# Quantised cross-attention product with a routed low-rank layer: the first tile's last products in other banks, the low part of b computed later, and reordered instruction lists

**Profiler page.** The page is one execution under the profiler, slowest core; times in us unless marked ns, Lnnn a source line. Parts: engine busy times, 40 slices in busy tenths (PEclk is TensorE's granted clock), DMA queues, the critical chain, the costliest instruction groups (busy, mean ns, idle before and its releaser), DMA issues.

```text
span 78.1 us, 1532 instructions
## 1 busy us (share of the span) xinstructions
PE 70.1 (90%) x449; PEld 44.1 (57%) x449; DVE 58.5 (75%) x221; ACT 58.2 (75%) x101; POOL 58.7 (75%) x83
## 2 busy tenths in 40 slices
PE   4999868799989999989999999999999999998800
PEld 1334323254535698877944455576486897894600
DVE  4478997879839959999999699989893995435330
ACT  4993999999378995899999979894954179434320
POOL 6972768583889799899898899688997606993900
PEclk9999999999999999999999999999999999999999
DMA  0799999999999999997516094698797689866265
GB/s 0 197 322 418 413 424 409 420 413 405 411 414 409 405 405 413 411 411 296 134 34 269 0 190 79 70 172 169 141 132 134 134 191 403 346 266 266 106 248 196
DMA packets 17096, 20.85 MB, mean 267 GB/s; under 512 B 12352, under 2 KB 12352, under 8 KB 17088
## 3 DMA queue, kind: packets, MB, share of 16 engines
q1 hardware_dynamic: 16944, 20.75, 79.2%
q10 hardware_dynamic: 144, 0.00, 0.1%
HBM read 13.67 MB, written 4.19 MB: 229 GB/s over the span
## 4 chain that ended last, share of the span: by engine, by line
PE 46%; DMA 21%; SPq 14%; DVE 11%; issue 2%; ACT 1%; ACTq 0%
DMA x_all<-in_x_dram 21%; PE bank L923 18%; SPq L201 9%; PE bank L1017 5%; PE bank L1005 5%; PE bank L1045 5%; PE bank L1047 4%; PE bank L1046 4%; SPq L198 3%; DVE x_all L694 3%; PE bank L1024 2%; DVE stats L649 2%; PE bank L1030 1%; PE bank L984 1%; DVE bank L749 1%
## 5 line engine op out<-in xcount | busy, mean ns | idle before, releaser
L923 PE MATMUL bank<-q,a1T 128*128 128x512 f16 x128 | 31.6, 379 | 1.1 <-POOL q L308 0.6
L308 POOL TENSOR_SCALAR q<-ctx_f,fixed,given 128x1024 uint8<-128x1024 f32 x16 | 19.1, 1202 | 5.1 <-DMA ctx_f<-in_ctx_dram 4.8
L923 PEld LDWEIGHTS bank<-q,a1T 128*128 128x128 f16 x128 | 11.6, 98 | 13.5 <-issue 2.7
L649 DVE BATCH_NORM_STATS2 stats<-x_all 128x6 f32<-128x512 f32 x16 | 10.6, 685 | 3.0 <-DMA x_all<-in_x_dram 3.0
L694 DVE SCALAR_TENSOR_TENSOR x_all<-bank,fixed,x_all 128x512 f32<-128x512 f32 x16 | 11.6, 741 | 1.4 <-PE bank L923 1.4
L348 POOL TENSOR_TENSOR x_all<-ctx_f,x_all 128x512 f32<-128x512 f32 x6 | 7.6, 1277 | 4.9 <-ACT ctx_f L522 4.7
L483 ACT ACTIVATE unread<-x_all,ln 128x1024 bf16<-128x1024 f32 x8 | 9.1, 1143 | 1.4 <-DVE ln L703 1.4
L1068 PE MATMUL bank<-warm 128*128 128x512 f16 x26 | 8.6, 494 | 1.2 <-DVE warm L777 1.2
L443 ACT ACTIVATE q<-x_all,shift,scale 128x512 uint8<-128x512 f32 x10 | 7.8, 810 | 1.9 <-DVE shift L673 1.1
L344 POOL TENSOR_TENSOR ctx_f<-bT,ctx_f 128x1024 f16<-128x1024 f32 x4 | 8.6, 2142 | 0.8 <-ACT ctx_f L514 0.6
L1005 PE MATMUL bank<-wT,x2T 128*128 128x136 f32 x64 | 8.7, 280 | 0.0
(11 more groups left out here) (124 smaller groups left out, 131.1 us busy)
## 6 DMA issues: line engine op xcount, KB each, us to landing
ctx_f<-in_ctx_dram SPq DMA_DIRECT2D x16, 512.0 KB, 14.5
x_all<-in_x_dram SPq DMA_DIRECT2D x7, 512.0 KB, 11.8
out_dram<-x_all SPq DMA_DIRECT2D x6, 512.0 KB, 3.3
out_dram<-x_all SPq DMA_DIRECT2D x4, 256.0 KB, 2.2
wT<-in_down_dram SPq DMA_DIRECT2D x1, 544.0 KB, 15.5
x_all<-in_x_dram SPq DMA_DIRECT2D x2, 256.0 KB, 3.7
bT<-in_up_dram SPq DMA_DIRECT2D x1, 512.0 KB, 16.9
ctx_f<-ctx_f SPq DMA_TRANSPOSE x8, 3.1
```

The source lines that it names most:

```text
L308: ts(low_bytes(q2[:, k, :]), ctx_f[:, n, :], r_s2, g_z2, ALU.mult, ALU.add).then_inc(q2_ready, 1)
L649: mark(nc.vector.bn_stats(stats[:, 6 * h:6 * h + 6], x_half(t, h)))
L923: return nc.tensor.matmul(banks[MAIN[t][h]][:, :], a1T[:, t, k, :], q2[:, k, H * h:H * h + H], start=(k == 0), stop=(k == K - 1))
```

**Old kernel.**

| | before |
|---|---|
| median of 3 executions | 79.93 us (79.88 to 80.06) |
| profiled execution, its own time | 79.89 us |
| span in its trace | 78.1 us |
| TensorE matmul busy | 70.1 us (90%) |
| VectorE busy | 58.5 us (75%) |
| ScalarE busy | 58.2 us (75%) |
| GpSimd busy | 58.7 us (75%) |
| data moved by DMA | 20.85 MB, mean 267 GB/s |

**Task.**

```python
def fake_quant(x, scale, zp):                  # to the integers 0..255 and back
    q = jnp.clip(jnp.round(x / scale + zp), 0, 255)
    return (q - zp) * scale

def reference(x, ctx, s1, z1, s2, z2, route_w, A, Bw):
    # x (2, 512, 1024), ctx (2, 1024, 1024), float32
    x = x + fake_quant(layernorm(x), s1, z1) @ fake_quant(ctx, s2, z2)
    n = layernorm(x)
    logits = n @ route_w.T                     # 8 experts
    v, i = top_k(logits, 1)
    weight = one_hot(i, 8) * v
    h = einsum("bsd,erd->bser", n, A)          # rank 16 for each expert
    return x + einsum("bser,eor->bso", weight[..., None] * h, Bw)
```

**Modification.** Banks, one GpSimd step and the order of every list.

Tile 0's last products go into banks 2 and 3, as those of tiles 1 to 6, in place of 0 and 1. They now wait for the reading of the logits that lay in banks 2 and 3, and those of tile 1 wait for `finish(0)`. The low part of b moves on GpSimd from before the second context's first block to behind its last. The lists of loads and of each engine's instructions are reordered, TensorE's so that `lora(0)` stands behind seven blocks of tile 4 and most of tile 5. The buffers of the split tiles, which lie in freed context blocks, are assigned anew, with a wait that fits.

```diff
+        SPLIT_AT = (0, 1, 2, 3, K)
+        SPLIT_T_AT = (4, 5, 6, 7, K + 1)
...
-        LORA = [(0, 1)] + [(2, 3)] * 6 + [(4, 5)]
+        LORA = [(2, 3)] * 7 + [(4, 5)]
...
             load_ctx(0, 0)
+            load_x(2)
             load_ctx(0, 1)
-            load_x(2)
...
-            load_x(4)
             load_ctx(0, 6)
             load_ctx(0, 7)
-            load_x(5)
+            load_x(4)
             load_w()
             load_b()
+            load_x(5)
             load_ctx(1, 0)
             load_x(6)
-            load_x(7)
...
             load_ctx(1, 6)
+            load_x(7)
             load_ctx(1, 7)
             transpose_a1(5)
-            store(0)
...
             transpose_a1(7)
+            store(0)
...
-            low_part_of_b()
             quantise_ctx(1, 0)
...
             quantise_ctx(1, 7)
+            low_part_of_b()
             newton(7)
...
             copy_x2T(2, 1)
+            quantise(5)
             root(6)
+            evict_a1T(4)
             centre(5)
...
             pick(3)
-            finish(2, 0)
             join(7, 0)
             split_variance2(6)
+            finish(1, 1)
...
-                    pe.wait_ge(x2T_ready, 2 + h + 1)
+                    pe.wait_ge(lo_ready, h + 1)
                 elif t == T - 1:
 
                     pe.wait_ge(joined, 2 * (t - 1) + h + 1)
-                elif t >= 2:
+                else:
                     pe.wait_ge((taken if t - 1 in ADD_ON_POOL else res_ready)[t - 1], h + 1)
...
             transpose_a1(1, 0)
             block_product(0, 1)
+            transpose_a1(1, 1)
             block_product(1, 0)
-            transpose_a1(1, 1)
+            block_product(1, 1)
             block_product(0, 2)
             block_product(0, 3)
-            block_product(1, 1)
...
+            transpose_a1(4, 1)
             block_product(3, 7)
+            logits(1, 1)
+            block_product(4, 0)
             transpose_wh(0)
-            transpose_x2(2, 1)
-            logits(1, 1)
-            transpose_a1(4, 0)
-            lora(0, 0)
+            block_product(4, 1)
             logits(2, 0)
-            transpose_a1(4, 1)
+            block_product(4, 2)
             logits(2, 1)
-            lora(0, 1)
-            block_product(4, 0)
+            block_product(4, 3)
             transpose_wh(1)
-            block_product(4, 1)
-            block_product(4, 2)
+            block_product(4, 4)
             block_product(5, 0)
...
             block_product(5, 4)
-            lora(1, 0)
+            transpose_wh(2)
             block_product(5, 5)
+            lora(0, 0)
             block_product(5, 6)
             block_product(5, 7)
+            lora(0, 1)
+            half_product(6, 0, 0)
+            lora(1, 0)
...
+            lora(1, 1)
             half_product(6, 1, 1)
             lora(2, 0)
             logits_low(3)
-            lora(2, 1)
             half_product(7, 0, 0)
             half_product(7, 0, 1)
+            logits_high(4)
+            half_product(7, 1, 0)
             transpose_wh(3)
-            half_product(7, 1, 0)
+            half_product(7, 1, 1)
+            lora(2, 1)
```

More of the change, by code:

```diff
@@ L41, in build @@
     WHOLE = tuple(t for t in range(T) if t not in SPLIT)
-    LOW_ON_POOL = (3, 4, 5, 6)
+    LOW_ON_POOL = SPLIT
     ADD_ON_POOL = (4, 5, 6)
@@ L125, in last_half @@
             return ctx_f[:, K + t, H * h:H * h + H]
+        SPLIT_AT = (0, 1, 2, 3, K)
+        SPLIT_T_AT = (4, 5, 6, 7, K + 1)
         def x2_split(t):
-            return ctx_f[:, SPLIT.index(t), :].bitcast(F16)
+            return ctx_f[:, SPLIT_AT[SPLIT.index(t)], :].bitcast(F16)
         def x2_split_T(t):
-            return ctx_f[:, len(SPLIT) + SPLIT.index(t), :].bitcast(F16).rearrange("p (k m) -> p k m", m=P)
+            return ctx_f[:, SPLIT_T_AT[SPLIT.index(t)], :].bitcast(F16).rearrange("p (k m) -> p k m", m=P)
         banks = [bank(f"bank{i}", [P, H], F32) for i in range(8)]
@@ L384, in _ @@
             quantise_ctx(0, 3)
-            take_offset(1)
             quantise_ctx(0, 4)
@@ L389, in _ @@
             quantise_ctx(0, 7)
+            take_offset(1)
+            fold_w()
             newton(4)
-            take_offset(2)
-            fold_w()
-            low_part_of_b()
[L394 to L399, removed]
+            quantise_ctx(1, 0)
+            quantise_ctx(1, 1)
+            quantise_ctx(1, 2)
+            newton(5)
+            quantise_ctx(1, 3)
+            take_offset(2)
             quantise_ctx(1, 4)
@@ L403, in _ @@
             quantise_ctx(1, 6)
+            take_offset(3)
             quantise_ctx(1, 7)
+            low_part_of_b()
             newton(7)
             scale_x2(3)
+            low_part_of_x2(3)
+            scale_x2(4)
             take_offset(4)
-            low_part_of_x2(3)
             take_offset(5)
-            scale_x2(4)
-            take_offset(6)
             low_part_of_x2(4)
@@ L414, in _ @@
             low_part_of_x2(5)
-            take_offset(7)
             scale_x2(6)
+            take_offset(6)
             low_part_of_x2(6)
@@ L419, in _ @@
             add(4, 1)
+            take_offset(7)
             add(5, 0)
@@ L510, in high_part_of_x2 @@
                 act.wait_ge(scale2_ready, SPLIT.index(t) + 1)
-                if t == SPLIT[0]:
-                    act.wait_ge(q2_ready, K)
+                act.wait_ge(q2_ready, max(K, SPLIT_T_AT[SPLIT.index(t)] + 1))
                 nc.scalar.activation(x2_split(t)[:, 0:D], x_all[:, t, :], ACT.Identity,
@@ L553, in _ @@
             row_sum(0)
+            evict_a1T(0)
             quantise_half(1, 0)
-            evict_a1T(0)
             quantise_half(1, 1)
@@ L562, in _ @@
             root(3)
+            evict_a1T(2)
             row_sum(2)
-            evict_a1T(2)
             quantise_half(3, 0)
             quantise_half(3, 1)
+            row_sum(3)
             evict_a1T(3)
+            square_w()
             root(4)
-            row_sum(3)
+            high_part_of_b()
+            copy_x2T(0, 0)
+            square(0)
+            copy_x2T(0, 1)
+            square(1)
             quantise_half(4, 0)
[L571 to L574, removed]
+            copy_x2T(1, 0)
+            sums_of_w()
+            copy_x2T(1, 1)
             root(5)
-            square(0)
-            sums_of_w()
+            copy_x2T(2, 0)
             quantise_half(4, 1)
-            copy_x2T(1, 0)
+            copy_x2T(2, 1)
+            quantise(5)
             root(6)
[L581 to L586, removed]
+            evict_a1T(4)
             centre(5)
             square(2)
-            evict_a1T(4)
+            copy_whT(0)
+            quantise(6)
             square(3)
+            centre(6)
+            root2(3)
+            copy_whT(1)
             high_part_of_w()
-            copy_whT(1)
-            root2(3)
-            quantise(6)
             root(7)
-            centre(6)
             high_part_of_x2(3)
@@ L600, in _ @@
             quantise(7)
-            copy_whT(2)
             root2(4)
             centre(7)
+            copy_whT(2)
             high_part_of_x2(4)
@@ L608, in _ @@
             square(6)
+            root2(6)
             copy_whT(3)
-            root2(6)
+            high_part_of_x2(6)
             copy_x2T(7, 0)
-            high_part_of_x2(6)
             copy_whT(4)
-            square(7)
             take(4, 0)
+            copy_x2T(7, 1)
             copy_whT(5)
             take(4, 1)
-            copy_x2T(7, 1)
+            square(7)
             take(5, 0)
@@ L622, in _ @@
             take(6, 0)
+            take(6, 1)
             copy_whT(7)
-            take(6, 1)
             take_last_quarter()
@@ L808, in _ @@
             split_rest()
+            evict_a1T(3)
             half_stats(4, 0)
             half_stats(4, 1)
+            join(0, 0)
             var_of(4)
-            evict_a1T(3)
+            join(0, 1)
+            join(1, 0)
+            mean2(0)
+            join(1, 1)
+            mean2(1)
+            join(2, 0)
             half_stats(5, 0)
-            join(0, 0)
-            join(0, 1)
+            join(2, 1)
+            variance2(0)
             half_stats(5, 1)
-            join(1, 0)
@@ L818, in _ @@
             var_of(5)
-            join(1, 1)
-            mean2(0)
+            mean2(2)
             half_stats(6, 0)
-            mean2(1)
+            variance2(1)
             half_stats(6, 1)
-            join(2, 0)
-            variance2(0)
             var_of(6)
-            join(2, 1)
             pick(0)
+            evict_a1T(4)
+            join(3, 0)
+            pick(1)
+            join(3, 1)
             half_stats(7, 0)
-            variance2(1)
-            mean2(2)
-            join(3, 0)
+            mean2(3)
@@ L833, in _ @@
+            variance2(2)
             split_whT(0)
[L834 to L838, removed]
+            half_stats(7, 1)
             scales_of_w()
-            finish(0, 1)
-            half_stats(7, 1)
```

(108 more changed lines are left out.)

**Predicted.** The prediction took TensorE to bound the kernel from about 14 us on, without idle time from 36 to 60 us. Filling two holes gave 79.93 - 0.3 - 0.3 = 79.3 us, range 78.6 to 80.2 us.

**Outcome.** The kernel now needs 2.6% more time.

The changed kernel took 82.06 us (median; 81.96 to 82.36) against 80.00 us of the kernel before: 1.026 times as long, 95% interval 1.0234 to 1.0287. It is 2.06 us slower, where 79.3 us was forecast.

What follows compares the result with a forecast made beforehand.

Steps and rivals of the forecast that it cites:

- TensorE's early holes: TensorE's early waits of 0.24 us (tile 1's turned half) and 0.57 us (fourth context block); 0.3 us counted as filled.
- the hole of 0.30 us at 33.74 us: TensorE's wait for tile 0's picked values; blocks of tile 4 now stand there, 0.3 us counted as gained.
- the gain of 0.3 and 0.3 us: The two forecast savings on TensorE, from the early holes and from the wait at 33.74 us.
- ScalarE centres tile 5 about 1 us earlier: At tile 5, reached by TensorE around 39.5 us: earlier centring should have its transpose, landing at 40.0 before, just there.
- the sum: Whole kernel: 79.93 - 0.3 - 0.3 = 79.3 us, with nothing counted for waits behind 36 us.
- Moving the first last products: Moving lora(0), tile 0's last products, later in TensorE's list; claimed free by itself.
- The rival that was named: lora(1) and lora(2) wait for finishes through shared banks; with late tile 5, 1 us stalls, 80.3 us; slower: chance 0.25.

**Why the prediction was wrong.**

The main cause: TensorE reaches the low-part logits of tile 3 within 0.1 us of before (the product ahead of them starts at 52.91 us for 52.81), and then waits 2.5 us in three holes because the DMA transposes of tile 3's low part, of tile 7 and of tile 4's high part land too late. The kernel went from 80.00 to 82.06 us. Four things make the transposes late, and they share a queue, so that their prices do not add up:

- VectorE's subtraction for the low part of w shuts GpSimd out while it forms tile 3's low part, which took 3.18 us for 2.14, right behind b's low part (2.38 us). Tile 3's transpose is issued at 50.12 us for 48.94. Without the subtraction the kernel took 81.14 us. With b's low part put back alone it took 81.90 us: VectorE then was shut out instead, and the fetch of instructions told of below fell on tile 7's transpose, which took 4.4 us to land.
- The store of tile 0 has moved from 40.4 us to 53.2 us, into the middle of the transposes. Put behind them, it gave 81.36 us.
- A fetch of instructions falls among the transposes, which stand nearly still for 0.8 us behind it. Moved to an empty stretch by 24 idle matmuls, it gave 81.60 us.
- All together, that is b, the store and VectorE's stretch put back and the fetch moved, gave 80.19 us, 1.0035 times the kernel before (0.9995 to 1.0074). The banks, the later first last products, the loads and TensorE's list, but for those 24 matmuls, were still the changed ones in it.

Point by point:

- That TensorE's early holes shrink by 0.3 us was right. At the first transpose of tile 0's second norm, TensorE stood at 23.90 us with 23 blocks done, before at 24.62 us with 24; with 0.43 us a block that is 0.29 us ahead.
- That the hole of 0.30 us at 33.74 us closes was right for that wait, but a wait of 0.82 us took its place at 35.93 us: ScalarE stood 1.14 us in front of tile 5's quantisation, whose factors GpSimd now forms behind three context blocks, with tile 4's eviction next in its list. At 53 us the gain of 0.3 and 0.3 us had become a delay of 0.10 us.
- That ScalarE centres tile 5 about 1 us earlier failed with it: the centring ended at 36.92 us, before at 36.82, and its transpose was issued no earlier than before (36.9 us). Tile 5 does hold TensorE back: with tile 4's eviction moved ahead, TensorE waited 0.78 us in front of tile 5 instead, stood at 52.92 us, and the kernel took 82.45 us. So the hole at 35 us is no part of this loss; with the transposes in time it may cost, as one longer execution suggests (below).
- The loss itself came where no wait was expected. Before, the low part of tile 3 was issued at 48.94 us and landed after 3.6 us, at 52.5 us, and TensorE came for it at 53.05 us. That slack of 0.5 us was never counted, and it is less than the 1.2 us by which the issue moved. Its landing in the kernel before (last the us from issue):

```profile
ctx_f<-ctx_f SPq DMA_TRANSPOSE x1, 3.6
```

- The step that failed is the sum: it put every wait behind 36 us at nothing, where the three holes measured 2.5 us. It counted only holes in TensorE's list of before, which shows no idle time from 36 to 60 us. An engine without idle time does not show how near the next wait is. Moving the first last products was called free: they cost TensorE nothing themselves, but with them b's low part went into the stretch where GpSimd is on the path (busy 8.59 of 10 us from 40 to 50 us before, 9.64 after), tile 0's first `finish` waited 0.51 us on VectorE ahead of the subtraction for w, and the store moved.
- The rival that was named, waits for the shared banks 2 and 3, did not happen. In the list of TensorE's waits of the changed kernel the last products appear once, at the very end, much as before (0.3 us for 0.2):

```profile
PE bank L1021 <- DMA ctx_f<-ctx_f: 0.9, 1, 0.9
PE bank L927 <- ACT a1T L452: 0.8, 1, 0.8
PE bank L1028 <- DMA ctx_f<-ctx_f: 0.7, 1, 0.7
PE bank L927 <- DMA a1T<-a: 0.4, 1, 0.4
PE bank L1049 <- DVE whT_lo L770: 0.3, 1, 0.3
```

What stays open: how much b's low part costs by itself, since its place decides who wins the collision; and why three of ten executions of the kernel with all put back took about 81.1 us. One of the three has a trace: in it w landed 1.6 us later than in the trace without the 24 matmuls, and TensorE waited 1.6 us for tile 4's eviction. Whether that holds for the other two is not shown.

**What to carry to other kernels.**

Before a step is moved off one engine's list, ask for the slack of every transfer behind it, that is landing time against the time at which the reader comes, and not only for idle time of the busiest engine. In one in-order DMA queue a late entry delays all behind it, so a store goes behind the transposes that are waited for (here worth 0.70 us). What else enters the DMA engines beside a transfer that is waited for, a fetch of instructions here, belongs to the same check. Two steps on VectorE and GpSimd that shut each other out are worth placing where one of them is short: at 42.8 us the collision cost 1.03 us of a small step, which the kernel before could bear, and at 46.8 us it fell on the path.

**What the hardware showed.**

VectorE's subtraction with two inputs in SBUF and GpSimd's subtraction hardly share time: whichever began first ran at its full pace, and the other was held for most of the time that they overlapped (in the changed kernel GpSimd began 0.1 us later and took 3.18 us for 2.14; with b's low part and the store put back VectorE began 0.02 us later and took 3.21 us for 1.28). The Trainium skill, "SBUF — State Buffer", section "Who interferes with whom", says that a VectorE instruction with two SBUF inputs contends with a GpSimd instruction that reads SBUF, and that issue order decides who blocks; the trace agrees, with the four numbers above.

A fetch of instructions (16,384 bytes in its record) nearly halted the transposes around it for 0.5 to 1.2 us, in which they moved some 10 GB/s in place of some 200, and it moved from 51.0 to 47.3 us when TensorE's list grew by 24 matmuls, each recorded with its weight load. The Trainium skill, "Runtime: NRT & Kernel Launch", section "Instruction fetch mechanics", says that instructions are refilled in blocks of 16 KiB by the sequencer's own DMA queue; the size and the shift agree. That one of the 16 DMA engines serves the fetch and lags with its share of the transposes is inferred from the DMA share in the pause (0.06 to 0.08 in six of the traces, about one engine in 16) and was not shown.
